# An unshifted residual stream, its shift by DMA, and other stage orders, in an eight-core attention kernel

## What was changed

Stage D keeps the residual streams unshifted (`XU`, and `YU` for two steps) and adds at all 128 partitions in one instruction. Two DMAs per step and stream write the shifted copies `YS` and `XS`. Both copies of keys per pair write all 128 partitions, with a scale of 1 or 0 per partition, so that only 32 columns of `kT` are cleared at the start. All stage orders of stage D are others, and SyncE's program becomes such a list too. Stage B has new orders as well: the duos' outputs are turned and divided together at the end instead of one duo at a time, `ps_o` has one buffer instead of two, and `prob` 8 slots instead of 6. The diff is cut to its core.

```diff
@@ kernel and stage_a @@
+        XU = keep("XU", [P, BUF])
+            sp.wait_ge(a_xt, 1)
+            sp.dma_start(XS[0:half, 0:BUF], XU[0:half]).then_inc(x_moved, 16)
+            sp.dma_start(XS[half:, 1:BUF + 1], XU[half:]).then_inc(x_moved, 16)
...
-                    act.activation(XS[0:half, 0:BUF], ps[0:half, OWNBANK, :], ACT.Copy)
-                    act.activation(XS[half:, 1:BUF + 1], ps[half:, OWNBANK, :], ACT.Copy).then_inc(a_xt, 1)
+                    act.activation(XU[:], ps[:, OWNBANK, :], ACT.Copy).then_inc(a_xt, 1)
@@ stage_b @@
-PSLOTS = 6
+PSLOTS = 8
...
-        oacc = sb("oacc", [P, 2, OWN])
-        rden = sb("rden", [P, 2, OWNT, 2])
+        oacc = sb("oacc", [P, DUOS, OWN])
+        rden = sb("rden", [P, DUOS, OWNT, 2])
         ps_s = pb("ps_s", [P, SRING, 2, BANK])
         ps_e = pb("ps_e", [P, ERING, BANK])
-        ps_o = pb("ps_o", [P, 2, OWN])
+        ps_o = pb("ps_o", [P, OWN])
...
+            def finish(first, last, bank):
+                duos = slice(first, last)
+                dve.wait_ge(p_ot, last)
+                for t in range(OWNT):
+                    o = outputs_at(bank, t, duos)
+                    dve.reciprocal(rden[:, duos, t], o[:, :, :, GD]).then_inc(v_rden, 1)
+                    dve.wait_ge(v_rden, OWNT * int(first > 0) + t + 1)
+                    dve.tensor_tensor(otok[:, t, 2 * first * GD:2 * last * GD].rearrange("p (d j m) -> p d j m", j=2, m=GD),
+                                      o[:, :, :, 0:GD], rden[:, duos, t].unsqueeze(3).broadcast_to([P, last - first, 2, GD]),
+                                      ALU.mult)
...
+            run(((reduce, 0, 2, duo), (reduce, 1, 2, duo), (reduce, 2, 2, duo), (reduce, 3, 2, duo),
+                 (reduce, 4, 2, duo), (reduce, 5, 2, duo), (reduce, 6, 2, duo), (reduce, 7, 2, duo),
+                 (negated, None, 2, duo)))
+            finish(0, DUOS - 1, ps_s[:, 0, 0, :])
+            finish(DUOS - 1, DUOS, ps_s[:, 0, 1, :])
...
+                act.activation(oacc[:, n], ps_o[:], ACT.Copy).then_inc(a_oacc, 1)
...
+                if n == DUOS - 1 and i > 0:
+                    pe.wait_ge(v_max, UNITS * DUOS)
+                    outputs(i - 1, ps_s[:, 0, 0, :])
+
+            run(((scores, 5, 1, duo), (exp_scores, 5, 2, duo), (products, 0, 2, duo), (exp_scores, 6, 2, duo),
+                 (scores, 6, 1, duo), (exp_scores, 7, 2, duo), (products, 1, 2, duo), (exp_scores, 8, 2, duo),
+                 (exp_scores, 9, 2, duo), (scores, 7, 1, duo), (products, 2, 2, duo), (scores, 0, 0, duo),
+                 (exp_scores, 10, 2, duo), (exp_scores, 11, 2, duo), (products, 3, 2, duo), (scores, 1, 0, duo),
+                 (turn, None, 1, duo), (exp_scores, 12, 2, duo), (exp_scores, 13, 2, duo), (products, 4, 2, duo),
+                 (scores, 2, 0, duo), (exp_scores, 14, 2, duo), (exp_scores, 15, 2, duo), (products, 5, 2, duo),
+                 (scores, 3, 0, duo), (exp_scores, 0, 1, duo), (exp_scores, 1, 1, duo), (products, 6, 2, duo),
+                 (exp_scores, 2, 1, duo), (scores, 4, 0, duo), (exp_scores, 3, 1, duo), (products, 7, 2, duo),
+                 (exp_scores, 4, 1, duo)))
+            outputs(DUOS - 1, ps_s[:, 0, 1, :])
@@ stage_d, SyncE @@
+            def shift_y(n):
+                c = WORK[n][1] * P
+                sp.wait_ge(v_y, at(n))
+                sp.dma_start(YS[LOW, c:c + P], YU[LOW, n % 2]).then_inc(y_moved, 16)
+                sp.dma_start(YS[HIGH, c + 1:c + P + 1], YU[HIGH, n % 2]).then_inc(y_moved, 16)
+
+            def shift_x(n):
+
+                l, t = WORK[n]
+                c = t * P
+                if t + 1 < BUFT:
+                    sp.wait_ge(v_xlo, kv(n + 1))
+                sp.wait_ge(v_x, fed(n))
+                sp.dma_start(XS[LOW, c:c + P], XU[LOW, c:c + P]).then_inc(x_moved, 16)
+                sp.dma_start(XS[HIGH, c + 1:c + P + 1], XU[HIGH, c:c + P]).then_inc(x_moved, 16)
+
+            run(((load_share, None, 10, kv), (shift_y, None, 10, at), (move_v, None, 9, at),
+                 (shift_x, None, 10, passed_on), (load_ff, None, 9, kv), (load_wo, None, 9, kv)))
@@ stage_d, GpSimd @@
-            run(((add_q, 0, 1, at), (add_k, 0, 1, kv), (normalize_q, 0, 1, at), (normalize_k, 0, 1, kv),
-                 (table, None, 0, kv), (add_k, 1, 1, kv), (normalize_k, 1, 1, kv), (add_q, 1, 0, at),
-                 (split_share, None, 1, kv), (normalize_q, 1, 0, at)))
+            run(((normalize_q, 0, 2, at), (add_q, 1, 2, at), (normalize_q, 1, 2, at), (add_k, 0, 2, kv),
+                 (normalize_k, 0, 2, kv), (add_k, 1, 2, kv), (normalize_k, 1, 2, kv), (table, None, 1, kv),
+                 (split_share, None, 2, kv), (add_q, 0, 1, at)))
@@ stage_d, VectorE @@
-                dve.memset(kT[:], 0.0).then_inc(v_const, 1)
+                dve.memset(kT[:, :, :, P:P + WIN], 0.0).then_inc(v_const, 1)
+                dve.tensor_reduce(halves[:], ident[:].rearrange("p (h c) -> p h c", h=2), AX.X, ALU.add).then_inc(v_const, 1)
...
-                if (l - 1, t) in WORK:
-                    dve.wait_ge(v_x, fed(WORK.index((l - 1, t))))
+                dve.wait_ge(x_moved, 32 * (1 + (passed_on(WORK.index((l - 1, t))) if l else 0)))
...
-                c = t * P
+                c, last = t * P, P
                 dve.wait_ge(p_wo, at(n))
+                need(dve, y_moved, 32 * at(n - 2))
                 if t == LAST_BEFORE:
-                    dve.scalar_tensor_tensor(out=YS[HIGH, c + P:c + P + 1], in0=ff[HIGH, P - 1:P], scalar=keepcol[HIGH],
-                                             in1=XS[HIGH, c + P:c + P + 1], op0=ALU.mult, op1=ALU.add)
-                    dve.tensor_tensor(YS[HIGH, c + 1:c + P], ff[HIGH, 0:P - 1], XS[HIGH, c + 1:c + P], ALU.add)
-                else:
-                    dve.tensor_tensor(YS[HIGH, c + 1:c + P + 1], ff[HIGH, 0:P], XS[HIGH, c + 1:c + P + 1], ALU.add)
-                dve.tensor_tensor(YS[LOW, c:c + P], ff[LOW, 0:P], XS[LOW, c:c + P], ALU.add).then_inc(v_y, 1)
+                    last = P - 1
+                    dve.scalar_tensor_tensor(out=YU[:, n % 2, last:P], in0=ff[:, last:P], scalar=keepcol[:],
+                                             in1=XU[:, c + last:c + P], op0=ALU.mult, op1=ALU.add)
+                dve.tensor_tensor(YU[:, n % 2, 0:last], ff[:, 0:last], XU[:, c:c + last], ALU.add).then_inc(v_y, 1)
...
-                c = t * P
+                c, last = t * P, P
                 bias = b2col[:, l:l + 1]
-                width = P - 1 if t == LAST_BEFORE else P
                 dve.wait_ge(p_w2, fed(n))
                 if t == LAST_BEFORE:
-                    dve.tensor_scalar(edge[HIGH], ff[HIGH, P - 1:P], bias[HIGH], keepcol[HIGH], ALU.add,
-                                      ALU.mult).then_inc(v_edge, 1)
-                dve.scalar_tensor_tensor(out=XS[HIGH, c + 1:c + 1 + width], in0=ff[HIGH, 0:width], scalar=bias[HIGH],
-                                         in1=YS[HIGH, c + 1:c + 1 + width], op0=ALU.add, op1=ALU.add)
-                last = dve.scalar_tensor_tensor(out=XS[LOW, c:c + P], in0=ff[LOW, 0:P], scalar=bias[LOW],
-                                                in1=YS[LOW, c:c + P], op0=ALU.add, op1=ALU.add)
+                    last = P - 1
+                    dve.tensor_scalar(edge[:], ff[:, last:P], bias, keepcol[:], ALU.add, ALU.mult).then_inc(v_edge, 1)
+                end = dve.scalar_tensor_tensor(out=XU[:, c:c + last], in0=ff[:, 0:last], scalar=bias,
+                                               in1=YU[:, n % 2, 0:last], op0=ALU.add, op1=ALU.add)
                 if t == LAST_BEFORE:
                     dve.wait_ge(v_edge, l + 1)
-                    last = dve.tensor_tensor(XS[HIGH, c + P:c + P + 1], edge[HIGH], YS[HIGH, c + P:c + P + 1], ALU.add)
-                last.then_inc(v_x, 1)
...
-            run(((split_share, None, 2, kv), (maxima, 0, 2, at), (less_max, 0, 2, at), (maxima, 1, 2, at),
-                 (less_max, 1, 2, at), (denominators, 0, 2, at), (scale_y, None, 3, fed), (denominators, 1, 2, at),
-                 (gain_y, None, 3, fed), (rotate_k, 0, 1, kv), (divide, 0, 2, at), (sum_k, 0, 1, kv),
-                 (gated, None, 3, fed), (sum_k, 1, 1, kv), (divide, 1, 2, at), (residual_x, None, 3, fed),
-                 (split_x_high, None, 0, kv), (split_x_low, None, 0, kv), (rotate_k, 1, 1, kv), (sum_q, 1, 0, at),
-                 (rotate_q, 1, 0, at), (sum_q, 0, 0, at), (rotate_q, 0, 0, at), (residual_y, None, 2, at)))
+                    end = dve.tensor_tensor(XU[:, c + last:c + P], edge[:], YU[:, n % 2, last:P], ALU.add)
+                end.then_inc(v_x, 1)
+
+            run(((less_max, 1, 2, at), (scale_y, None, 3, fed), (rotate_q, 1, 1, at), (gain_y, None, 3, fed),
+                 (denominators, 0, 2, at), (rotate_k, 0, 1, kv), (gated, None, 3, fed), (divide, 0, 2, at),
+                 (sum_k, 0, 1, kv), (residual_x, None, 3, fed), (sum_k, 1, 1, kv), (denominators, 1, 2, at),
```

(97 more changed lines are left out.)

178 lines of the change are left out of this document (78 added, 100 removed).

## The computation

```python
def shift_tokens(t):
    a, s = jnp.split(t, 2, -1)
    s = jnp.pad(s, ((0, 0), (1, 0), (0, 0)))[:, :-1]
    return jnp.concatenate([a, s], -1)
...
for i in range(DEPTH):      # DEPTH = 6
    x = attn_layer(shift_tokens(x), Wqkv[i], q_scale[i], k_scale[i], Wo[i]) + x
    x = ffn_layer(shift_tokens(x), ln_g[i], ln_b[i], W1[i], b1[i], W2[i], b2[i]) + x
...
xn = _layernorm(x, axis=-1)
s = _L0_attn_ref(xn, L0_attn_Wv, L0_attn_Wk, L0_attn_Wq, L0_attn_Wo, L0_attn_bo)
g = _silu(_L0_ffn_ref(xn, ...))
x = x + s * g
```

## Baseline

| | |
|---|---|
| median of 3 runs | 561.49 us (559.71 to 564.02) |
| the profiled execution: time, span of its slowest core | 560.55 us, 557.8 us |
| busy over the span: PE, PEld, DVE, ACT, POOL | 88%, 64%, 81%, 77%, 48% |
| mean granted TensorE clock of each core, lowest to highest | 0.947 to 0.954 |

### Profiler output for the unedited kernel

One profiled execution on the slowest core, in us unless ns is written; L12 is line 12 of the kernel. 1 busy time (PEld: TensorE's weight loads), 2 busy tenths in 40 slices (PEclk: granted clock), 3 DMA queues, 4 the chain that ended last, 5 costly groups with the idle time before them and its releaser, 6 DMA issues. The chain is left out here.

```text
span 557.8 us, 14160 instructions; the slowest of 8 cores (554.3 to 557.8 us)
## 1 busy us (share of the span) xinstructions
PE 492.6 (88%) x5048; PEld 354.9 (64%) x5048; DVE 449.4 (81%) x929; ACT 432.2 (77%) x885; POOL 266.0 (48%) x225
## 2 busy tenths in 40 slices
PE   0668699999856999999998879999999999999983
PEld 0433244454434787788776757778877887878763
DVE  5659388897098999899996969989999999989752
ACT  3842488778736899899987887889998999899763
POOL 5051111000059666576573477656667766755500
PEclk9985599999968999999999989999999999999997
DMA  5079711000003324332264023632235511521220
GB/s 142 1 117 280 241 39 40 2 1 1 2 1 84 97 69 97 76 77 76 77 153 120 1 64 99 183 79 72 59 101 132 139 33 47 158 76 44 53 58 10
DMA packets 24292, 44.66 MB, mean 80 GB/s; under 512 B 4896, under 2 KB 9264, under 8 KB 23840
## 3 DMA queue, kind: packets, MB, share of 16 engines
q1 hardware_dynamic: 22672, 41.89, 27.7%
q0 software_dynamic: 688, 1.41, 1.8%
q10 hardware_dynamic: 864, 0.47, 0.4%
HBM read 19.50 MB, written 0.13 MB: 35 GB/s over the span
## 5 line engine op out<-in xcount | busy, mean ns | idle before, releaser
L817 POOL TENSOR_TENSOR rotn<-rot,rnorm 128x512 f32<-128x512 f32 x82 | 86.3, 1053 | 60.3 <-ACT rnorm L1042 47.9
L466 DVE TENSOR_REDUCE part<-ps_s 128x2 f32<-128x1024 f32 x64 | 77.0, 1224 | 19.0 <-PE ps_s L558 17.9
L510 ACT ACTIVATE prob<-ps_e 128x512 f32<-128x512 f32 x128 | 69.6, 597 | 20.4 <-PE ps_e L582 18.5
L813 POOL TENSOR_TENSOR rot<-rot 128x512 f32<-128x512 f32 x42 | 53.7, 1279 | 45.6 <-DVE rot L885 45.6
L1006 ACT ACTIVATE kT<-turns 64x512 f32<-64x512 f32 x84 | 49.7, 591 | 6.2 <-PE turns L1121 3.4
L808 POOL TENSOR_TENSOR rot<-rot 128x512 f32<-128x512 f32 x40 | 51.2, 1279 | 5.8 <-DVE rot L885 5.8
L1121 PE MATMUL turns<-ident,rotn 128*128 128x128 f32 x328 | 48.7, 279 | 4.0 <-POOL rotn L817 2.0
L582 PE MATMUL ps_e<-qs,ks 32*128 32x256 f32 x256 | 46.1, 363 | 5.6 <-ACT prob L510 5.6
L1132 PE MATMUL qvp<-w_hi,x_hi 128*128 128x512 f32 x82 | 40.2, 490 | 12.0 <-DVE x_lo L874 5.1
L582 PEld LDWEIGHTS ps_e<-qs,ks 32*128 32x128 f32 x256 | 28.8, 199 | 34.0 <-ACT prob L510 17.5
L800 POOL TENSOR_TENSOR tab<-rope_sb,scales 128x256 f32<-128x256 f32 x21 | 15.5, 738 | 69.7 <-POOLq L395 62.9
(11 more groups left out here) (161 smaller groups left out, 1246.2 us busy)
## 6 DMA issues: line engine op xcount, KB each, us to landing
vwin<-vtile SPq DMA_DIRECT2D x120, 128.0 KB, 2.4
w_raw<-in_lqkv SPq DMA_DIRECT2D x18, 512.0 KB, 4.3
vwin<-vtile SPq DMA_DIRECT2D x80, 64.0 KB, 2.0
wo_sb<-in_lwo SPq DMA_DIRECT2D x6, 512.0 KB, 6.6
w_sb<-in_lw SPq DMA_DIRECT2D x6, 384.0 KB, 7.6
ks<-w_hi SPq DMA_DIRECT2D x8, 256.0 KB, 8.4
w_sb<-in_lw SPq DMA_DIRECT2D x6, 192.0 KB, 7.6
xin<-in_x_all SPq DMA_DIRECT2D x4, 256.0 KB, 9.1
```

Source lines behind the costliest of these rows:

```text
L466: dve.tensor_reduce(part[:, d % 2, t, :, c:c + 1], ps_s[:, SSLOT["scores", u] % SRING], AX.X, ALU.max).then_inc(v_max, 1)
L510: act.activation(prob[:, i % PSLOTS], ps_e[:, ESLOT["exp", i] % ERING], ACT.Exp, scale=GD ** -0.5).then_inc(a_exp, 1)
L813: pool.tensor_tensor(rot[:, 1, HEADS[h]], rot[:, 1, HEADS[h]], rot2[:, 1, HEADS[h]], ALU.add).then_inc(g_addk[h], 1)
L817: pool.tensor_tensor(rotn[:, part, HEADS[h]], rot[:, part, HEADS[h]], rnorm[:, part, HEADS[h]].unsqueeze(2).broadcast_to([P, PAIRS, HD]), ...
```

## Forecast, written ahead of the run

It took stage D as bound by three nearly full engines (PE, DVE, ACT) running side by side in fixed orders. Gains of 6 + 1 + 3 = 10 us, 9 kept, gave 561.5 - 9 = 552.5 us, range 539 to 567.

## Measured

The edit cost 4.2% of the run time.

The changed kernel takes 586.26 us (median of 4, 583.72 to 589.47), the kernel before 561.68 us beside it. The ratio is 1.042, with a 95% interval from 1.036 to 1.048: slower, by some 24 us.

What follows compares the result with a forecast made beforehand.

Steps and rivals of the forecast that it cites:

- The new orders win 3 us by less waiting: Stage D: new orders leave each DMA several stages of other work to land in; 3 us gained, called a guess.
- The shift's DMAs are hidden: Shifted copies of x and y: DMAs land in about 2.0 us behind other work, so they were counted as costing nothing.
- the way named as the strongest to the other side: Stage D centering: y shift, queued behind window moves, 0.6 us late in each of 19 steps; 10 us not gained, 573 us.
- Half of 12.1 us of additions passes to the end, 6 us: Stage D, VectorE: one 64-partition addition fewer per stream saves 12.1 us; as PE is fuller, half counts, 6 us.
- The key copies stay as long, and clearing less of kT gives 1 us: Stage D: key copies unchanged in number and assumed length; less clearing at its start saves most of 2.2 us, 1 counted.
- Stage B is worth net 0: Stage B: 28 of 32 small output matmuls leave the loop but return in the last duo with their division; net 0.

## Looking back

### Why the prediction was wrong

**The outcome and its main cause.** Forecast were 552.5 us, faster; measured were 586.3, slower by 4.2%, some 24 us. Most of it is the new orders of stage D: put on the kernel before together with the new stage B, with the old additions and key copies, they give 572.0 us, while the new stage B alone gives 557.1, so that the same instructions in other orders cost 14.7 us (2.6%). The second cause is the y shift by DMA: with it alone undone the ratio falls from 1.042 to 1.025, 10 us. The x shift, and the longer key copies with the shorter clearing of kT, are about 1 us each and not told apart from nothing, and stage B wins 3.4 us.

**"The new orders win 3 us by less waiting."** This is the step that failed by most, a term of -3 that measured +14.7. It was a guess, drawn from the look that each DMA had several stages in front of it, and not from walking the new lists against the rows. In the last six steps a step of 18.3 us became 18.9; the first two steps lost 3.9 us and one in the middle 2.5. The edits around it tell where it is sensitive. With GpSimd's key addition held back so that it no longer collides with VectorE's subtraction of x, that subtraction fell from 25.7 to 6.1 us in all, and the kernel gained nothing (575.8 against 572.0 us), since VectorE then waited for TensorE's output projection. With VectorE's division for the second half of the heads moved in front of the second half's key sum, the sum came about 1.6 us later and the step became 1.2 us longer (597.4 us).

What the traces suggest: in the old order, VectorE's division ended 3.0 us before its next query sum, since TensorE turned the outputs and went on to the queries:

```profile
398.17 0.68 DVE L938 TENSOR_TENSOR on<-turns,rdenD 128x512 f32<-128x512 f32 x1
...
401.88 0.69 DVE L905 TENSOR_REDUCE ssum<-sqD 128x8 f32<-128x512 f32 x1 [0.44 <-ACT sqD L1011]
```

In the new one 4.7 us lie between them (399.71 and 404.44 us), as TensorE does both halves of the output projection, a turning of keys and one of queries first. That this stretch sets the step's length is argued from the traces and from the two edits, not shown: it grew by 1.7 us and the step by 0.6, and no run mended the order. Why the new lists are slower stays open; that they are is measured.

**"The shift's DMAs are hidden."** For the x shift this held within the noise (1.3 us). For the y shift it failed, and the way named as the strongest to the other side, a y shift that arrives late, was real. Its size was put as 0.6 us in every step; measured were 17.5 us in nine waits together on the slowest core, the longest 4.9 us. Its reason was put as window moves in front of the shift. The longest waits come instead from the weight loads in front of it on the same queue: with those cut to 16 columns the kernel takes 575.9 us, level with the y shift undone. And the window moves, which stand behind the shift, became late themselves: TensorE's idle time before the products that read them is 0.1 to 0.2 us over the cores without any shift by DMA and 5.1 to 8.5 us with both. The price came from the 2.0 us in which the smaller window moves land in the median; that leaves out what is large in front of a DMA, and what it delays behind it.

**"Half of 12.1 us of additions passes to the end, 6 us."** The saving on VectorE is real (one addition of 128 partitions takes 292 ns, one of 64 took 282), but the shift that it needs took more. With the weight loads cut, the steps 0 to 20 take 365.8 to 369.3 us with the shift by DMA and 373.1 to 375.7 us with the additions split again and the loads whole, some 6 us that go the way the forecast had it, though a part of them can be the loads'. The last steps behind them lose as much: 52.4 to 56.4 us with the shift by DMA, 47.2 to 49.2 us without. Both kernels end at a ratio of 1.025.

**"The key copies stay as long, and clearing less of kT gives 1 us."** A copy took 687 ns instead of 591. It changed in two things, 128 partitions for 64 and a scale with one value per partition, and no run parts them. The Trainium skill, "ScalarE: Activation LUTs", section "What ACT_TABLE_LOAD costs", states about 93 ns for each such operand; the trace agrees, 96 ns more, if the partitions cost nothing. It was off the path or nearly: with the longer copies and the shorter clearing 572.8 us, with neither 572.0. Clearing kT did fall from 2.2 to 0.5 us; what that gave at the end was not run alone.

**"Stage B is worth net 0."** It won 3.4 us (0.994, 0.992 to 0.996).

### What to carry to other kernels

A change of fixed stage orders is a change of its own and has to be timed alone, apart from the data flow that it comes with; here the same instructions in new orders cost more than all else together. When a DMA replaces an instruction on a path between engines, price it with the largest transfers that can stand ahead of it on its queue, not with the median landing; look at what stands behind it on that queue, and at the last steps, where less other work covers its landing. And where an instruction grew because two engines collide, look at the wait behind it before counting the gain: taking 19.6 us out of one stretched instruction was worth nothing here.

### What the runs showed of the hardware

A SBUF-to-SBUF DMA of 32 KB, 1.9 us in the median, took 6.8 us behind four weight loads of 1.6 MB in all on the same queue, issued from 4.3 us before the shift on; with loads of 16 columns the longest on that core took 4.0 us. A VectorE subtraction of two SBUF operands rose from 0.29 to 1.32 us when a GpSimd addition had started 0.09 us earlier. A ScalarE copy of 512 columns took 687 ns with a scale per partition and 128 partitions, and 591 ns without and with 64 partitions.
